# Four slots for each band of the depthwise convolutions, and the channel means in other PSUM banks

**Profile.** How to read it: one execution, slowest core, us unless ns; L and a number is a source line. 1 busy time by engine, 2 the same in 40 slices (tenths; PEclk the granted TensorE clock), 3 DMA queues, 4 the chain that set the end, 5 groups by cost and what they waited for, 6 DMA issues and landing times. The chain is left out here.

```text
span 2440.7 us, 38536 instructions
## 1 busy us (share of the span) xinstructions
PE 2067.9 (85%) x11748; PEld 1344.8 (55%) x11748; DVE 1738.6 (71%) x3185; ACT 1311.8 (54%) x1706; POOL 1479.3 (61%) x1187
## 2 busy tenths in 40 slices
PE   3022468999998999999999999999869999999984
PEld 2000345666665666666666676666537666666642
DVE  2399877667888667888765655654325678999988
ACT  0021234566665466665666666655412577777784
POOL 0253455677786577876765555544334688888952
PEclk9999678999999899999999999999855799999998
DMA  1554532123232122221111111111021112333335
GB/s 51 122 144 110 142 96 54 36 78 97 80 97 74 39 69 75 70 71 51 52 52 44 44 47 50 36 30 30 17 80 41 34 35 73 97 103 95 97 97 175
DMA packets 122978, 175.98 MB, mean 72 GB/s; under 512 B 26774, under 2 KB 122523, under 8 KB 122779
## 3 DMA queue, kind: packets, MB, share of 16 engines
q1 hardware_dynamic: 122778, 173.53, 25.9%
HBM read 116.24 MB, written 57.19 MB: 71 GB/s over the span
## 5 line engine op out<-in xcount | busy, mean ns | idle before, releaser
L962 DVE SCALAR_TENSOR_TENSOR cv<-pad,taps,cv 128x448 f32<-128x448 f32 x448 | 343.7, 802 | 1.7
L1214 PE MATMUL hid_ps<-mid_y,up 98*128 98x448 f32 x672 | 289.1, 567 | 20.0 <-DVE mid_y L1005 17.7
L745 POOL TENSOR_TENSOR root<-var,consts 112x4 f32<-112x4 f32 x112 | 137.4, 1227 | 231.4 <-DVE var L1024 231.4
L1313 PE MATMUL yz_ps<-h,down 128*97 128x448 f32 x672 | 274.8, 545 | 0.0
L749 POOL TENSOR_TENSOR lo<-sq,hi 97x448 bf16<-97x448 f32 x112 | 115.8, 1034 | 172.4 <-ACT hi L829 172.4
L1103 PEld LDWEIGHTS x_ps<-consts,root 112*97 112x97 f32 x1344 | 168.3, 167 | 90.1 <-issue 63.3
L1537 DVE TENSOR_REDUCE g_top<-g_pre_ps 128x1 f32<-128x1344 f32 x105 | 163.5, 1557 | 67.9 <-PE g_pre_ps L1565 67.9
L818 ACT ACTIVATE h<-hid_ps 128x1344 f32<-128x1344 f32 x112 | 144.6, 1291 | 118.0 <-PE hid_ps L1214 117.3
L861 ACT ACTIVATE sq<-x 97x448 f32<-97x448 f32 x112 | 64.6, 577 | 265.7 <-DVE x L1070 265.7
L1103 PE MATMUL x_ps<-consts,root 112*97 112x112 f32 x1344 | 194.0, 267 | 13.7 <-POOL root L763 9.4
L1444 POOL TENSOR_SCALAR g_h_cut<-g_h 128x448 f32<-128x448 f32 x105 | 144.7, 1378 | 97.7 <-ACT g_h L1485 95.1
(11 more groups left out here) (244 smaller groups left out, 5511.4 us busy)
## 6 DMA issues: line engine op xcount, KB each, us to landing
sx<-in_x SPq DMA_DIRECT2D x336, 56.0 KB, 1.9
xb<-in_x SPq DMA_DIRECT2D x112, 168.0 KB, 3.5
xc<-conv_stream SPq DMA_DIRECT2D x112, 168.0 KB
xin<-in_x SPq DMA_DIRECT2D x112, 168.0 KB
ffn_stream<-x SPq DMA_DIRECT2D x105, 168.0 KB
g_x<-ffn_stream SPq DMA_DIRECT2D x105, 168.0 KB
g_xf<-ffn_stream SPq DMA_DIRECT2D x105, 168.0 KB, 2.6
out<-g_o SPq DMA_DIRECT2D x105, 168.0 KB, 2.5
```

The source lines that it names most:

```text
L745: tt(root3[:, :], var3[:, :], half, ALU.pow).then_inc(n3_pw, 1)
L962: ins = stt(o, src, taps[:, k, at_:at_ + 1], o, ALU.mult, ALU.add)
L1214: last = mm(hid_ps[:, m, 0:T], up[:, 128 * m:128 * m + 128], y2[0:CX, :], start=True, stop=True)
L1313: last = mm(y_ps[0:CM, 0:T], down[:, m, :], h[:, m, :], start=(m == 0), stop=(m == HB - 1))
```

**Old kernel.**

| | before |
|---|---|
| median of 3 runs | 2439.37 us (2434.79 to 2445.11) |
| the profiled execution's own time | 2442.63 us |
| its span | 2440.7 us |
| TensorE matmul busy | 2067.9 us (85%) |
| VectorE busy | 1738.6 us (71%) |
| ScalarE busy | 1311.8 us (54%) |
| GpSimd busy | 1479.3 us (61%) |
| mean granted TensorE clock | 0.934 |

**Computes.**

```python
x = x + _L0_conv_ref(_gn(x), ...)
t = _to_tokens(x)
t = t + _L1_attn_ref(_ln_t(t), ...)
t = t + _L1_ffn_ref(_ln_t(t), ...)

def _L0_conv_ref(x, ...):
    s0, s1, s2 = jnp.split(x, NS, axis=1)          # 3 x 32 channels
    s1 = _dwconv(s1 + s0, dw_w0, dw_b0)            # 3x3, depthwise
    s2 = _dwconv(s2 + s1, dw_w1, dw_b1)
    x = jnp.concatenate([s0, s1, s2], axis=1)
    x_flat = jnp.transpose(x.reshape(B, C, N), (0, 2, 1))
    y = _ln(x_flat, ln1_g, ln1_b)
    qkv = (y @ qkv_w).reshape(B, N, 3, NH, HD)
    ...                                            # attention over channels, softmax
    x_flat = x_flat + y
    z = _ln(x_flat, ln2_g, ln2_b)
    h = jax.nn.gelu(z @ mlp1_dw @ mlp1_uw + mlp1_ub, approximate=False)
    z = h @ mlp2_dw @ mlp2_uw + mlp2_ub
    x_flat = x_flat + z
```

**Modification.** Every band now has four slots (`j // 4, j % 4`), so a block's seven bands fill all 28. The nine taps of a band are laid out by a table, three in its first slot and two in each of the others, and the second convolution, seven slots behind, is set so that the slots carry five, four, four and five taps. The first convolution starts at slot -47 for -40. The statistics keep their 21 slots by a function of their own. The channel means go from `sm_ps` into `hid_ps`, the banks of the up product, behind the down product of the slot; `rows_read` now stands ahead of the up product and no longer ahead of the variance products. The group steps of VectorE and their product are put elsewhere in the slot, and TensorE no longer waits for the group copy behind its product. The ring of `s0` goes from four to three buffers.

```diff
@@ -446,9 +446,9 @@
     XCR, XIR, X3T, Y3T, RT = 17, 5, 15, 11, 16
-    SXR, XBR, S0R, UR, CR, MR = 3, 2, 4, 3, 2, 2
+    SXR, XBR, S0R, UR, CR, MR = 3, 2, 3, 2, 2, 2
     BT = IB * TILES
-    FIRST_CONV = 40
+    FIRST_CONV = 47
     BANDS = BLOCKS * TILES
...
@@ -589,13 +589,18 @@
             b, j = divmod(s + FIRST_CONV - off, BT)
+            return (TILES * b + j // 4, j % 4) if 0 <= b < BLOCKS else (None, None)
+
+        def stats_at(s):
+
+            b, j = divmod(s + FIRST_CONV - STATS, BT)
             return (TILES * b + j // 3, j % 3) if 0 <= b < BLOCKS and j < 3 * TILES else (None, None)
 
-        NORM, XSUM, CONV1, CSUM = -6, -5, 6, 10
+        NORM, XSUM, CONV1, CSUM = -6, -5, 7, 12
         STATS, GROUPS = -31, -10
...
@@ -692,12 +697,12 @@
                     n, p = band_at(s - 1, 0)
-                    if p == 2:
+                    if p == 3:
                         sp.wait_ge(tap[0], 9 * n + 9)
                     n, p = band_at(s - 1, CONV1)
-                    if p == 2:
+                    if p == 3:
                         sp.wait_ge(tap[1], 9 * n + 9)
...
@@ -833,7 +838,7 @@
                                 act.wait_ge(m_st[k], 16 * (n - MR + 1))
-                            ac(mrow[k][:, n % MR, :], sm_ps[0:IB, 0:T], ACT.Identity).then_inc(m_act[k], 1)
+                            ac(mrow[k][:, n % MR, :], hid_ps[0:IB, k, 0:T], ACT.Identity).then_inc(m_act[k], 1)
                     n, p = band_at(s, NORM)
...
@@ -938,23 +943,25 @@
 
-                def tap_of(k, s, off, kw):
-
-                    n, kh = band_at(s, off)
-                    if n is None:
+                TAPS = (((0, 1, 2), (3, 4, None), (5, 6, None), (7, 8, None)),
+                        ((0, 1, 2), (None, 3, 4), (None, 5, 6), (None, 7, 8)))
+
+                def tap_of(k, s, off, place):
+
+                    n, p = band_at(s, off)
+                    if n is None or TAPS[k][p][place] is None:
                         return
-                    t = n % TILES
+                    t, at_ = n % TILES, TAPS[k][p][place]
+                    kh, kw = divmod(at_, 3)
                     ready = (in0, in1)[k]
-                    if kw == 0:
-                        if kh == 0:
-                            if n >= CR:
-                                dve.wait_ge(cv_st[k], 64 * (n - CR + 1))
-                                dve.wait_ge((usum, csum)[k], n - CR + 1)
-                            dve.wait_ge(ready, n + 1)
-                        if kh == 2 and t < TILES - 1:
-                            dve.wait_ge(ready, n + 2)
+                    if at_ == 0:
+                        if n >= CR:
+                            dve.wait_ge(cv_st[k], 64 * (n - CR + 1))
+                            dve.wait_ge((usum, csum)[k], n - CR + 1)
+                        dve.wait_ge(ready, n + 1)
+                    if at_ == 6 and t < TILES - 1:
+                        dve.wait_ge(ready, n + 2)
                     o, src = as_rows(cv[k][:, n % CR, :]), rows(pad[k], t, kh, kw)
-                    at_ = 3 * kh + kw
                     wait_n(dve, tap[k], 9 * n + at_)
...
@@ -1031,10 +1038,6 @@
                     chains(s, 2, b=("proj",))
-                    b = block_at(s, GROUPS + 1)
-                    if b is not None:
-                        for name in ("copy", "gsq", "gvar", "var"):
-                            group_step(b, name)
                     if has(s + LT):
...
@@ -1051,13 +1054,18 @@
                         tt(y3_t(CM, t), x3_t(all_ch, t), x_ps[0:CM, 0:T], ALU.mult).then_inc(n3_y, 1)
-                    n, p = band_at(s, STATS)
+                    n, p = stats_at(s)
                     if n is not None:
                         nc.vector.bn_stats(stats[:, p, n % TILES, :], sx[:, k % SXR, :]).then_inc(st_ok, 1)
+                    for off, names in ((GROUPS, ("aggr", "sq", "moment")), (GROUPS + 1, ("gsq", "gvar", "var")), (GROUPS + 2, ("shift",))):
+                        b = block_at(s, off)
+                        if b is not None:
+                            for name in names:
+                                group_step(b, name)
                     if chain_e(s, 0) is not None and chain_b(s, 0) is not None:
...
@@ -1072,6 +1080,9 @@
                         ts(var2[:, :], sm_ps[0:CH, VAR:VAR + NCH], 0.0, EPS_CONV, ALU.max, ALU.add).then_inc(n2_cp, 1)
+                    b = block_at(s, GROUPS)
+                    if b is not None:
+                        group_step(b, "copy")
                     chains(s, 1, b=("keyed",))
...
@@ -1083,13 +1094,6 @@
                         stt(x3_t(all_ch, t), x_ps[0:CM, 0:T], proj1_b[:, 0:1], x3_t(all_ch, t), ALU.add, ALU.add).then_inc(f_x4, 1)
-                    b = block_at(s, GROUPS)
-                    if b is not None:
-                        for name in ("aggr", "sq", "moment"):
-                            group_step(b, name)
-                    b = block_at(s, GROUPS + 2)
-                    if b is not None:
-                        group_step(b, "shift")
                     pair_of_taps(s + 1, 0)
...
@@ -1139,18 +1143,15 @@
 
-                def xsum_done(s):
-
-                    return sum(1 for q in range(SLOTS[0], s + 1) if band_at(q, XSUM)[1] == 2)
-
-                def csum_done(s):
-
-                    return sum(1 for q in range(SLOTS[0], s) if band_at(q, CSUM)[1] == 0)
-
                 def rows_read(s):
 
-                    wait_n(pe, m_act[0], xsum_done(s))
+                    wait_n(pe, m_act[0], sum(1 for q in range(SLOTS[0], s + 1) if band_at(q, XSUM)[1] == 2))
                     wait_n(pe, m_act[1], sum(1 for q in range(SLOTS[0], s + 1) if band_at(q, CSUM)[1] == 0))
+
+                def group_read(s):
+                    b = block_at(s, GROUPS)
+                    if b is not None:
+                        pe.wait_ge(g_dve, at(b, G_DVE, "copy"))
 
...
@@ -1210,6 +1211,7 @@
                         wait(pe, h_ok, t)
+                        rows_read(s - 1)
                         for m in range(HB):
...
@@ -1263,43 +1265,6 @@
                         last.then_inc(kv_state, 1)
-                    b = block_at(s, GROUPS + 1)
-                    if b is not None:
-                        wait(pe, n3_cp, s - 1)
-                        wait(pe, n2_cp, s)
-                        links_read(s, 1, b="raw", e="mix")
-                        links_read(s, 2, b="proj")
-                        rows_read(s - 1)
-                        pe.wait_ge(g_dve, at(b, G_DVE, "moment"))
-                        for a in range(3):
-                            near = [c for c in range(3) if abs(c - a) < 2]
-                            for c in near:
-                                last = mm(sm_ps[:, GR + 2 * a:GR + 2 * a + 2], const(f"group{c}{a}"), mv[:, c, :],
-                                          start=(c == near[0]), stop=(c == near[-1]))
-                        last.then_inc(g_pe, 1)
-                        pe.wait_ge(g_dve, at(b, G_DVE, "copy"))
-                    n, p = band_at(s, XSUM)
-                    if p == 2:
-                        wait(pe, n3_cp, s - 1)
-                        wait(pe, n2_cp, s)
-                        links_read(s, 3, b="mix")
-                        links_read(s, 1, b="raw", e="mix")
-                        links_read(s, 2, b="proj")
-                        wait_n(pe, m_act[1], csum_done(s))
-                        wait_n(pe, m_act[0], n)
-                        pe.wait_ge(xsum, 2 * n + 2)
-                        mm(sm_ps[0:IB, 0:T], const("image_mean"), xb[:, n % XBR, 2, :], start=True, stop=True).then_inc(m_pe[0], 1)
-                    n, p = band_at(s, CSUM)
-                    if p == 0:
-                        wait(pe, n3_cp, s - 1)
-                        wait(pe, n2_cp, s)
-                        links_read(s, 3, b="mix")
-                        links_read(s, 1, b="raw", e="mix")
-                        links_read(s, 2, b="proj")
-                        wait_n(pe, m_act[0], xsum_done(s))
-                        wait_n(pe, m_act[1], n)
-                        pe.wait_ge(csum, n + 1)
-                        mm(sm_ps[0:IB, 0:T], const("image_mean"), u[:, n % UR, :], start=True, stop=True).then_inc(m_pe[1], 1)
                     if has(s - 2):
...
@@ -1312,13 +1277,37 @@
                         last.then_inc(down_ok, 1)
+                    n, p = band_at(s, XSUM)
+                    if p == 2:
+                        wait_n(pe, m_act[0], n)
+                        pe.wait_ge(xsum, 2 * n + 2)
+                        mm(hid_ps[0:IB, 0, 0:T], const("image_mean"), xb[:, n % XBR, 2, :], start=True, stop=True).then_inc(m_pe[0], 1)
+                    n, p = band_at(s, CSUM)
+                    if p == 0:
+                        wait_n(pe, m_act[1], n)
+                        pe.wait_ge(csum, n + 1)
+                        mm(hid_ps[0:IB, 1, 0:T], const("image_mean"), u[:, n % UR, :], start=True, stop=True).then_inc(m_pe[1], 1)
```

(26 more changed lines are left out.)

**After the run.** New time over old: 1.011, so slower.

| | before | after |
|---|---|---|
| median | 2440.58 us (2434.79 to 2445.11, 4 runs) | 2467.06 us (2464.82 to 2470.45, 4 runs) |
| profiled execution, its span | 2442.63 us, 2440.7 us | 2470.45 us, 2468.6 us |
| first gelu of phase 2 starts | 336.1 us | 362.5 us |
| last gelu of phase 2 starts | 1746.6 us | 1769.8 us |
| from the first to the last | 1410.5 us | 1407.3 us |

The kernel became slower by 26.5 us: the ratio is 1.011, with a 95% interval of 1.0095 to 1.0124. The two starts of the gelus cut the execution in three. 26.4 us of the difference stand ahead of the first one; what lies behind it differs by no more than profiles of these kernels do anyway: the stretch behind the last gelu, which the change does not touch, took 692.1 to 698.8 us in the six profiles of this document.

A forecast was written before the change was run, and what follows sets the result against it. Once the tiles run, TensorE was taken to bound the kernel, with VectorE setting the pace in heavy stretches and ahead of the tiles. 2439 - 25 - 6 + 13 gave about 2421 us, range 2392 to 2450.

The forecast's parts named there:

- 13 us for moved taps: Ahead of the first tile: the earlier start moves 16 taps of block 1 there, 196 for 180, costing 13 us.
- The 25 us from spreading the taps: In the tiles from block 2 on: some 60 turns go from 13.2 to about 12.8 us, saving about 25 us.
- heavy turns: Tile turns with six taps, 14.8 and 13.8 us: VectorE busy 12.1 us a turn, more than TensorE's floor.
- floor of 12.0: In the tiles: TensorE needs at least 12.0 us a turn; VectorE with four or five taps needs about 11.0.
- light turns: Tile turns at 12.0 to 12.2 us, with few taps left or, in the opposing case, said to have none.
- The 6 us from the other banks and the group order: Variance products stop waiting behind mean products, TensorE no longer stands for the group copy: estimated 5 to 8 us saved.
- The way to the other side that I named: Light turns rise from 12.0 to 13.3 us, nothing saved, longer prologue stays: about 2455 us; slower by over 0.5% got 0.14.
- phase 3 is untouched: Phase 3 was claimed to be untouched by the change, so it added no term to the sum.

**Why the prediction was wrong.**

The prediction was 2421 us: 25 us saved by spreading the taps, 6 us by the other banks and the group order, 13 us lost ahead of the first tile. The measured time is 2467.06 us for 2440.58.

**The main cause is the work moved ahead of the first tile.** Starting the first convolution seven slots earlier puts it, and block 1's bands behind it, where no tile runs yet. VectorE was already busy 203 of the 236 us from 100 us to the first gelu of before. The first gelu came at 362.5 us for 336.1, 26.4 us later, and the measured loss is 26.5 us. With the spacing and the start undone alone, the first gelu was at 338.8 us and the kernel took 2444.37 us; with only the start moved by four slots in the kernel before, the first gelu came 24.4 us later and the kernel was 16.0 us slower; with the changed kernel started three slots later (and one ring of buffers cut to fit), the first gelu came 14.0 us earlier and the kernel took 2456.94 us. The prediction had this step, as 13 us for moved taps: right in kind and half in size. I priced 16 taps at 0.80 us and nothing else. There were 14 more (204 for 190), and the taps came to 14.7 us more, as each was a little longer too. The statistics that moved along and other work were 3.3 us, and 8.4 us were idle time, 6.6 of it VectorE waiting for the group product, which the new order puts right ahead of the copy and of which one more now stands ahead of the first gelu. I had put statistics and waits at nothing, and counted the new group order as a gain only.

**The 25 us from spreading the taps did not come.** The term was 60 turns (a turn is the time between two gelus) brought from 13.2 to 12.8 us. The sum was off at its base: over the 780 us from 636 us on, the kernel before holds 60.0 turns of 13.0 us, not 13.2, which leaves 12 us. The changed kernel came near the 12.8, with 60.4 turns of 12.9 us. The mechanism was off as well: I read the heavy turns (those with six taps), 14.8 and 13.8 us against a floor of 12.0, as VectorE at its limit. Three things were in them that spreading does not touch, or not by capacity. First, TensorE's own channel means. Timeline of two of them in the kernel after:

```profile
1014.75 0.92 PE L1289 MATMUL hid_ps<-u,consts 128*4 128x448 f32 x2
...
1028.70 0.92 PE L1284 MATMUL hid_ps<-xb,consts 128*4 128x448 f32 x2
```

That is 0.92 us each; two in three slots are 0.6 us a turn, two in four 0.46, and the sum over the kernel is the same. Second, the stall at the group steps, with turns of 18.4 and 20.0 us and TensorE at its lower clock level for 13 us behind it, which I did not look for; with the old spacing and the new group order those two turns are 17.3 and 12.7 us, so most of the stall goes without the spacing. Third, I took the light turns as having no taps; one of the two convolutions still gave them three (46 taps in the 180 us from 816 us on, 14.8 turns). What remained, the kernel changed in part: the old heavy stretch went from 14.8 to 13.8 us a turn and the light one from 12.2 to 13.3. From the first to the last gelu the profiles differ by 3.2 us, which is within what two profiles of such kernels differ by: phase 3 alone, untouched, differs by up to 6.7 us. Part of a real gain was taken back by GpSimd: with four slots a band, three of its six operations fell into one slot, and the tap that needs the third waited 1.8 to 2.3 us, 17.9 us over tiles 14 to 61. With these operations spread as 2, 1, 2, 1 the kernel took 2452.0 us, and its tiles 1390.5 us, for 1410.5 before and 1407.8 with the old spacing and the same banks. So spreading with the early start brings the tiles 16 to 17 us, if GpSimd's work is spread too. Not all of that is the spreading: where 24 taps were moved ahead of the tiles and nothing else was changed, the tiles gave back 8 to 14 us, so the 14 moved here should give 5 to 8 us by themselves (an estimate), and the even spacing the rest, some 8 to 12.

**The 6 us from the other banks and the group order did not come either.** TensorE no longer waits behind the means, but the means had stood in front of the products that spread the root of the third norm, and filled TensorE's time until GpSimd had that root. Moved behind the down product, they left that time open: 24.7 us of waits for the root over tiles 14 to 61 for 2.5 before, and 25.1 us with the old spacing too. The net loss is smaller, as the means themselves had waited for 10.7 us before: TensorE's idle time in these tiles rose from 29.0 to 38.5 us. The group order did bring a gain, some 7 and 8 us at two group steps with the old spacing, and this loss ate it. With these two parts alone the kernel took 2444.37 us, a ratio of 1.0022 (1.0006 to 1.0038): a small loss. That the moved means make the wait is read from the order of TensorE's work, as no run moved them alone; 2.7 us of the loss stand ahead of the first gelu, where VectorE waits once more for the group product.

**The way to the other side that I named** was that the light turns rise to 13.3 us and nothing is saved while the longer start stays, at 2455 us. The light turns did rise, to 13.3 us, and nothing was saved. But VectorE being full was not all of it: with GpSimd's operations spread, the tiles took 17 us less at the same number of taps. Its 2455 us came out 12 us short mostly because it used the same 13 us for the start, where 26 were due.

That phase 3 is untouched held: 694.1 us before from the last gelu to the end, and 692.1 to 698.8 us in the kernels since, which is also how far a single profile can be trusted.

**What to carry to other kernels.**

Ahead of the first output of this pipeline one engine, VectorE, set the pace, and work moved there cost its full time, with its waits (24.4 us for 24 taps and four statistics); in the steady part the same work gave back a third to a little over a half. So count what a longer lead puts there, operation by operation, statistics and group steps too. When one engine's work is given a new period, lay out all engines' operations by slot modulo that period: here VectorE became even and GpSimd did not. And an operation that seems to be in the way may be what fills a wait; look at what the engine would do next without it. Last, check the base of a saving as carefully as its goal: here the goal of 12.8 us a turn was nearly met, from a base that was 13.0 and not 13.2.

**What the runs showed of the hardware.**

How long a tap takes depends on what GpSimd does beside it. In the kernel after, from 100 us to the first gelu, the taps of the common form (L969) took 0.68 us on average where GpSimd was idle (122 taps) and 1.19 us where it worked (58 taps). In the tiles those beside a working GpSimd took 0.74 us. Single first taps (L967) took much longer. Timeline of the kernel after, 354 to 358 us: a first tap on VectorE, and GpSimd's two adds at the same time.

```profile
354.33 3.02 DVE L967 TENSOR_SCALAR cv<-pad,taps,tap_b 128x448 f32<-128x448 f32 x1
354.96 1.13 POOL L777 TENSOR_TENSOR xin<-x,xin 97x448 f32<-97x448 f32 x1
...
356.05 1.05 POOL L782 TENSOR_TENSOR pad<-pad,s 128x448 f32<-128x448 f32 x1
```

The form takes 0.50 us at its shortest; this one took 3.02 and ended just behind GpSimd's second add. The Trainium skill, in SBUF — State Buffer, section Who interferes with whom, says that VectorE in a 2-port performance mode, which `tensor_scalar` can enter, contends with GpSimd for a shared pair of ports, and that the one that comes second "fully blocks". The time of this tap fits that; the trace does not show which mode it ran in. Either way a price per tap read from the tiles is too low for the stretch ahead of them, where an average tap took 0.84 us.

The idle time of TensorE at the group step cost twice, as the products behind it ran on at the lower clock: in the kernel before, the six passes of the up product took 4.85 us behind a wait of 4.44 us, and 2.42 to 2.52 us in nearly all other turns. The granted clock stayed at the lower level from 793 to 806 us, with TensorE busy for 12.74 of these 13 us. The Trainium skill, in TensorE: Matmul & The Clock Gate, section HAM oscillation — how this bites in real kernels, describes for a kernel that waits for its DMAs how a wait is followed by products on a cold array. The trace agrees with that order of events, here behind a wait for VectorE.
